# Attention's bf16 products in four strips of 32 columns, in a one-core transformer kernel

## The chip, the core and the metric

The kernel runs on one core of a Trainium2 chip. The metric is the device time of one execution in microseconds (us), the median of several runs. One execution was also taken by the hardware profiler; all rows below come from it. PE is the tensor engine's matmul side, PEld its weight loads, DVE the vector engine, ACT the scalar engine, POOL GpSimd, SP the engine that issues most DMAs.

## The reference, cut to what matters

Two layers over 8 sequences of 128 tokens with 256 channels; in the attention of the second layer the axes are swapped, so its "tokens" are the 256 channels (N), and its 128 features are 16 heads of 8. The part the change touches is this one:

```python
q = proj(Wq, bq, query).reshape(b, HD, H, n)      # HD = 8, H = 16, n = 256
k = proj(Wk, bk, key).reshape(b, HD, H, n)
v = proj(Wv, bv, value).reshape(b, HD, H, n)
q, k = rotary(q), rotary(k)
scores = jnp.einsum('bdhn,bdhm->bhnm', q, k) / np.float32(np.sqrt(HD))
prob = jax.nn.softmax(scores, axis=-1)
x = jnp.einsum('bhnm,bdhm->bdhn', prob, v)
out = jnp.einsum('oi,bin->bon', Wm, x.reshape(b, d_model, n)) + bm[None, :, None]
```

Before it stand a long convolution and a mixture of 32 experts, behind it a mixture of 8 experts. They aren't changed.

## The kernel before

q and k are held as sums of bf16 parts, stacked on the partitions: `KST` and `QST` (four places each, `b % 4`) carry 9 parts of 8 features, 72 rows (`NT`), for each of the 16 heads of a sequence, and three more rows for the maximum (75 rows, `SROWS`). For each of the 128 heads (8 sequences of 16), the kernel does this:

- `smax(H)`, line 997, makes the 256x256 scores with two bf16 products of a 72x128 stationary and a 72x256 moving operand, side by side in one PSUM bank, 4 or 5. DVE's `rowmax(H)`, line 1465, reduces the bank to row maxima `MX` (one TENSOR_REDUCE per head). `smax(H)` waits until `rowmax(H-2)` has freed its bank (`s_max`).
- After the last head of a sequence, DVE splits the negated maxima into three bf16 parts (`maxparts`, lines 1476 to 1480), PE transposes them (`maxturn`, line 1012), DVE copies them (`maxcopy`, line 1486), and SP writes them with three DMAs into three rows of `QST` (line 358, semaphore `mrow_in`).
- `scores(G)`, line 1046, makes the transposed scores of two heads with the maximum subtracted: four bf16 products of a 75x128 stationary and a 75x256 moving operand into two banks. ACT takes the exponential of both banks at once (line 682) into `PX`.
- `values(Q, m)`, line 1061, multiplies the probabilities of four heads by V, in fp32: four products with a stationary operand of 32 columns each, `PS[32 * j:32 * j + 32, 6, 0:L]`, so four heads stand side by side in the columns of the array. The profile shows each fp32 product as two matmuls.

PE, DVE and ACT each run a list written out by hand, and semaphores hold them together. There are 64 steps G, 8 for each sequence. PE's step is: scores(G), one smax, values, another smax (two in the first four steps), and, at fixed places in a sequence, transposes and projections over the full 128 columns: `back` (line 1078, at steps 2 and 3 of the next sequence), `maxturn` (step 4), `outturn` (line 1086, step 5), `project` (line 1091, step 6), `xturn` (line 1098, step 7); in the first sequence two projections at line 1111 and a `maxturn` instead. 20 heads' smax come ahead of the first step (`EARLY`), so the list of heads runs out at G = 51, and the last 12 steps hold only scores, values and the full-width work. A `maxturn` belongs to the next sequence; its scores can only start when the three DMAs have landed.

Of the kernel before, what the change touches and what calls it, by code (L numbers as in the profile page):

```python
# [30 lines left out]
B, S, L = 8, 128, 256  # L31
P = 128
# [11 lines left out]
NPLACE = 4  # L44
# [7 lines left out]
NT = 9 * HD  # L52
SROWS = NT + 3
# [4 lines left out]
def build(nc, x, ctx_in, g_xattn, g_ffn, ssm, dskip, gate_w, wgu, wdn, wsgu, wsdn, enc,  # L58
          wq, bq, wk, bk, wv, bv, wm, bm, rw, wa, wb, out):
    es = ExitStack()  # L60
    with es:
# [56 lines left out]
        PS = es.enter_context(nc.psum_tensor("PS", [P, 8, 512], F32))  # L118
# [74 lines left out]
        KST = stacks(R1[:, 0:4096], (r2(8192, 2048), r2(0, 2048)))  # L193
        QST = stacks(R1[:, 4096:8192], (r2(10240, 2048), SAF[:, 0:2048]))
# [564 lines left out]
        def _(pe):  # L759
# [73 lines left out]
            for g in range(4):  # L833
                pe.wait_ge(z_done, NH)
                for i in range(4):
                    b, lb = 2 * g + i // 2, i % 2
                    last = pe.transpose(PS[:, 2 + g, i * P:i * P + P], OL[:, lb * B + b, :], IDF[:, :])
# [12 lines left out]
            for c in range(QC):  # L850
# [4 lines left out]
                for k in range(LB):  # L855
                    for i in range(2):
                        last = pe.transpose(PS[:, 6 + c % 2, (2 * k + i) * P:(2 * k + i + 1) * P],
                                            XN[:, 2 * c + i, k * P:k * P + P], IDF[:, :])
# [29 lines left out]
            for k in range(1, B):  # L888
                last = pe.matmul(PS[:, 1, k * E0:256], ONB[:, :], flat[:, 0:(B - k) * E0], start=False,
                                 stop=True, skip_group_check=True)  # L890
# [4 lines left out]
            for b in range(B):  # L895
                pe.wait_ge(oh_ok, b + 1)
                for e in range(E0):
                    k, eo = divmod(e, 2)
                    last = pe.matmul(PS[eo * SLOTC:eo * SLOTC + SLOTC, 0, k * 2:k * 2 + 2], OH[:, b, :, e],  # L899
                                     RH[:, b, :], start=(b == 0 and e < 2), stop=True, skip_group_check=True)  # L900
# [68 lines left out]
            for k in range(KT0):  # L969
# [3 lines left out]
                if 3 <= k < KT0 - TAIL + 3:  # L973
                    for b in range(B):
                        last = combine(k - 3, b)
# [11 lines left out]
            def smax(H):  # L987

                b, h = divmod(H, NH)
                if H == 0:  # L990
                    pe.wait_ge(qp_free, 2)
                if h == 0:
                    pe.wait_ge(st_in[b % NPLACE], 16 * 6 * (b // NPLACE + 1))
                if H >= 2:
                    pe.wait_ge(s_max, H - 1)
                for m in range(LB):
                    last = pe.matmul(PS[:, 4 + H % 2, m * L:m * L + L], QST[b % NPLACE][0:NT, h, m * P:m * P + P],  # L997
                                     KST[b % NPLACE][0:NT, h, :], start=True, stop=True)
                last.then_inc(s_pe, 1)


# [16 lines left out]
            for b in range(B):  # L1018
                for k in range(KT0 - TAIL, KT0):
                    last = combine(k, b)  # L1020
# [12 lines left out]
            def scores(G):  # L1033

                b, g = divmod(G, UN)
                if g == 0:
                    pe.wait_ge(mrow_in, 48 * (b + 1))
                if G == 0:
                    pe.wait_ge(qp_free, QC - 1)
                if G == 1:  # L1040
                    pe.wait_ge(mo_x, QC)
                if G >= 2:
                    pe.wait_ge(p_ok, G - 1)
                for hh in range(2):
                    for m in range(LB):
                        last = pe.matmul(PS[:, 2 * (G % 2) + hh, m * L:m * L + L],  # L1046
                                         KST[b % NPLACE][0:SROWS, 2 * g + hh, m * P:m * P + P],
                                         QST[b % NPLACE][0:SROWS, 2 * g + hh, :], start=True, stop=True)
                last.then_inc(st_pe, 1)

            def values(Q, m):
# [62 lines left out]
            for b in range(B):  # L1114
                for g in range(UN):
                    G = b * UN + g
# [80 lines left out]
            for u in range(2 * E1):  # L1197
                c, e = divmod(u, E1)
                pe.wait_ge(ae_ok, u + 1)
                for t in range(4):  # L1200

                    last = pe.matmul(PS[:, 2 * c + t // 2, (t % 2) * L:(t % 2) * L + L],  # L1202
                                     AE[:, u % 2, t * P:t * P + P], WB[:, e, :],
                                     start=(e == 0 and t % 2 == 0), stop=True, skip_group_check=True)
# [469 lines left out]
```

## Time and profile before

| | us |
|---|---|
| runs | 513.22, 513.88, 515.10 (median 513.88) |
| profiled execution | 509.36, of which the span of its instructions is 507.6 |
| PE busy in the span | 429.1 (85%), weight loads 255.0 beside it |
| DVE busy | 300.3 (59%) |
| ACT busy | 144.0 (28%) |
| POOL busy | 140.6 (28%) |
| attention, from the first of lines 997, 1046 and 1061 to their last | 286.5 to 426.6 |

The profile page counts a matmul as busy until its modelled end, and matmuls overlap in the engine's pipeline. So the price of a matmul in a stream is the distance between starts, not its duration, which is longer. A timeline row merges neighbours of one line: its start, the stretch that the group covers, and the count.

### The profile page before, as it was taken

Reading aid. Unit: us, or ns where it says so; the run is one execution under the profiler, and the core shown is the slowest. Engines: PE = TensorE matmul, PEld = TensorE weight load, DVE = VectorE, ACT = ScalarE, POOL = GpSimd, SP = SyncE. Lnnn points to the kernel's source line nnn. Section 1 sums busy time; section 2 is a strip of 40 time slices with the busy share of each in tenths; the row PEclk is TensorE's granted clock in tenths of the full one; section 3 lists DMA queues with packets and bytes.
Section 4 is the critical chain, followed back from the end, with each engine's and each line's share of the span. In section 5 each row is a group of like instructions: output and inputs, shape, how many; then the busy total and the mean of one; then the engine's idle time right before and its main releaser. Section 6 shows DMA issues by size and latency. Waiting matters only on the chain.

```text
span 507.6 us, 7313 instructions
## 1 busy us (share of the span) xinstructions
PE 429.1 (85%) x2723; PEld 255.0 (50%) x2723; DVE 300.3 (59%) x663; ACT 144.0 (28%) x267; POOL 140.6 (28%) x210
## 2 busy tenths in 40 slices
PE   2179997599988999899645657999999989899996
PEld 2144544465934667557422214455555545465554
DVE  1858998867115565753354496988988833323212
ACT  2120110125041121110000002766777776221110
POOL 0856688600076512600211411001122231110000
PEclk9689999569598999989987755999999998899999
DMA  7791000020038677720517417554440000000101
GB/s 199 237 267 35 31 32 31 1 83 12 1 115 246 206 221 223 231 59 2 165 52 138 101 53 137 97 121 81 96 96 4 3 3 1 1 1 0 43 1 41
DMA packets 51052, 44.00 MB, mean 87 GB/s; under 512 B 5157, under 2 KB 49737, under 8 KB 51017
## 3 DMA queue, kind: packets, MB, share of 16 engines
q1 hardware_dynamic: 48304, 40.78, 30.7%
q0 software_dynamic: 800, 2.36, 1.4%
q10 hardware_dynamic: 1912, 0.39, 0.4%
q8 instruction: 22, 0.36, 0.3%
q14 instruction: 14, 0.11, 0.1%
HBM read 36.88 MB, written 6.45 MB: 85 GB/s over the span
## 4 chain that ended last, share of the span: by engine, by line
PE 65%; DVE 13%; issue 11%; DMA 3%; ACT 3%; POOL 2%; SPq 1%; DVEq 0%; POOLq 0%; ACTq 0%
PE PS L1202 6%; PE PS L1061 6%; PE PS L1165 6%; PE PS L997 6%; PE PS L875 5%; PE PS L958 5%; PE PS L1046 4%; DVE MX L1465 3%; PE PS L899 3%; PE PS L799 3%; PE PS L801 3%; PE PS L800 3%; DVE XN L1248 3%; PE PS L921 3%; PE PS L942 2%
## 5 line engine op out<-in xcount | busy, mean ns | idle before, releaser
L1465 DVE TENSOR_REDUCE MX<-PS 128x2 f32<-128x512 f32 x128 | 84.6, 686 | 12.4 <-PE PS L997 11.4
L682 ACT ACTIVATE R<-PS 128x1024 f32<-128x1024 f32 x64 | 65.4, 1024 | 38.6 <-PE PS L1046 38.2
L997 PE MATMUL PS<-R 72*128 72x256 bf16 x192 | 40.8, 304 | 7.4 <-DVE MX L1465 7.4
L958 PE MATMUL PS<-R 128*128 128x256 bf16 x384 | 45.1, 274 | 0.8 <-DVE R L1441 0.8
L419 POOL TENSOR_TENSOR RSB<-RSA,MH 128x2 f32<-128x2 f32 (+2 forms) x20 | 14.2, 712 | 105.9 <-issue 73.2
L958 PEld LDWEIGHTS PS<-R 128*128 128x128 bf16 x384 | 37.9, 99 | 9.2 <-issue 3.8
L1061 PE MATMUL PS<-R 128*32 128x256 f32 x512 | 41.1, 394 | 1.4 <-ACT R L692 1.0
L507 POOL DMA_INDIRECT R<-rows_d,IX x16 | 15.6, 974 | 75.5 <-DVE WS L1447 37.5
L1202 PE MATMUL PS<-WG,R 128*128 128x256 f32 x128 | 33.0, 404 | 1.3 <-DVE R L1630 1.2
L542 POOL TENSOR_TENSOR X<-X,R 128x256 f32<-128x256 f32 x8 | 5.8, 728 | 95.3 <-ACT R L705 95.3
L1437 DVE TENSOR_SCALAR R<-PS,WS 128x256 bf16<-128x256 f32 x16 | 7.7, 484 | 41.3 <-PE PS L942 41.3
L1630 DVE TENSOR_TENSOR R<-PS,R 128x512 f32<-128x512 f32 x16 | 11.0, 690 | 35.4 <-ACT R L749 35.4
L1046 PE MATMUL PS<-R 75*128 75x256 bf16 x192 | 30.3, 281 | 1.9 <-DMA R<-MR 1.8
L443 POOL TENSOR_TENSOR R<-R 128x1024 f32<-128x1024 f32 x16 | 30.2, 1900 | 5.0 <-PE PS L801 4.9
L1165 PE MATMUL PS<-CTX,WG 128*128 128x512 f32 x64 | 31.5, 616 | 0.0
L997 PEld LDWEIGHTS PS<-R 72*128 72x128 bf16 x192 | 14.6, 103 | 32.5 <-DVE MX L1465 22.3
L1248 DVE TENSOR_SCALAR XN<-X,MV,RS 128x256 f32<-128x256 f32 x32 | 22.0, 724 | 13.1 <-POOL RS L423 13.0
L1202 PEld LDWEIGHTS PS<-WG,R 128*128 128x128 f32 x128 | 24.1, 198 | 7.7 <-issue 2.9
L875 PE MATMUL PS<-CTX,SHW 128*128 128x512 f32 (+1 forms) x48 | 26.6, 715 | 0.0
L653 ACT ACTIVATE TH<-PS 128x176 f32<-128x176 f32 x16 | 5.1, 318 | 70.0 <-PE PS L921 70.0
L921 PE MATMUL PS<-WG,R 128*64 128x352 f32 x128 | 23.8, 496 | 0.0
L1328 DVE TENSOR_TENSOR R<-PS,R 128x1024 f32<-128x1024 f32 x16 | 19.6, 1223 | 5.4 <-PE PS L801 4.8
(229 smaller groups left out, 727.5 us busy)
## 6 DMA issues: line engine op xcount, KB each, us to landing
WG<-in_L_ffn_w_gate_up_dram SPq DMA_DIRECT2D x16, 704.0 KB, 5.7
WD<-in_L_ffn_w_down_dram SPq DMA_DIRECT2D x16, 352.0 KB
R<-kparts_d SPq DMA_DIRECT2D x24, 192.0 KB
R<-qparts_d SPq DMA_DIRECT2D x18, 192.0 KB
R<-kpad_d SPq DMA_DIRECT2D x1, 2048.0 KB, 8.0
kparts_d<-SA SPq DMA_DIRECT2D x4, 384.0 KB, 2.5
qparts_d<-WD SPq DMA_DIRECT2D x4, 384.0 KB, 4.1
SA<-qparts_d SPq DMA_DIRECT2D x6, 192.0 KB
```

Of the source, the lines that this page charges most:

```text
L443: pool.tensor_tensor(KV[:, h % 4, :].rearrange("p (k j i) -> p k j i", j=HD, i=HD), head.unsqueeze(3).to_broadcast([P, LB * B, HD, HD]), h ...
L682: act.activation(PX[:, G % 4].rearrange("p h m n -> p (h m n)"), PS[:, 2 * (G % 2):2 * (G % 2) + 2, :].rearrange("p a n -> p (a n)"), ACT. ...
L875: last = pe.matmul(PS[0:m, 4 - 2 * (u % 2) + half, :], SHW[:, k, half * SH + f0:half * SH + f0 + m], XNT[:, k, n2 * 512:n2 * 512 + 512], s ...
L921: last = pe.matmul(PS[eo * SLOTC:eo * SLOTC + SLOTC, 4, 0:2 * INTER], XB[:, k % 2, j, eo * SLOTC:eo * SLOTC + SLOTC], WG[:, (2 * k + eo) % ...
L958: last = pe.matmul(place(b), OHT[:, k % NO, b * P:b * P + P], Y[:, k % NO, s, :], start=(k == 0 and s == 0 and b % 2 == 0), stop=True, ski ...
L997: last = pe.matmul(PS[:, 4 + H % 2, m * L:m * L + L], QST[b % NPLACE][0:NT, h, m * P:m * P + P], KST[b % NPLACE][0:NT, h, :], start=True, ...
L1046: last = pe.matmul(PS[:, 2 * (G % 2) + hh, m * L:m * L + L], KST[b % NPLACE][0:SROWS, 2 * g + hh, m * P:m * P + P], QST[b % NPLACE][0:SROW ...
L1061: last = pe.matmul(PS[32 * j:32 * j + 32, 6, 0:L], V32[:, b % 2, m, 4 * q + j, :], PX[:, (2 * Q + j // 2) % 4, j % 2, m, :], start=(m == 0 ...
L1165: last = pe.matmul(PS[:, 4 + u % 2, :], WA[:, e, k, :], XNT[:, k, c * 512:c * 512 + 512], start=(k == 0), stop=(k == 1))
L1202: last = pe.matmul(PS[:, 2 * c + t // 2, (t % 2) * L:(t % 2) * L + L], AE[:, u % 2, t * P:t * P + P], WB[:, e, :], start=(e == 0 and t % 2 ...
L1248: ins = dve.tensor_scalar(XN[:, b, :], X[:, b, :], MV[:, b, 0:1], RS[:, b:b + 1], ALU.subtract, ALU.mult)
L1465: dve.tensor_reduce(MX[:, H % NH, :], PS[:, 4 + H % 2, :].rearrange("p (m n) -> p m n", m=LB), AX, ALU.max).then_inc(s_max, 1)
```

## The change

Each bf16 product of lines 997 and 1046, with a stationary operand of 128 columns, is issued as four products with 32 columns each. They have the same moving operand, and write partitions 0 to 31, 32 to 63, 64 to 95 and 96 to 127 of the same bank and columns as the one product did. The same numbers are computed, the semaphores and the order are the same; only the last of each run of products signals.

```diff
                 for m in range(LB):
-                    last = pe.matmul(PS[:, 4 + H % 2, m * L:m * L + L], QST[b % NPLACE][0:NT, h, m * P:m * P + P],
-                                     KST[b % NPLACE][0:NT, h, :], start=True, stop=True)
+                    for j in range(4):
+                        q0 = m * P + 32 * j
+                        last = pe.matmul(PS[32 * j:32 * j + 32, 4 + H % 2, m * L:m * L + L],
+                                         QST[b % NPLACE][0:NT, h, q0:q0 + 32], KST[b % NPLACE][0:NT, h, :],
+                                         start=True, stop=True)
                 last.then_inc(s_pe, 1)
...
                     for m in range(LB):
-                        last = pe.matmul(PS[:, 2 * (G % 2) + hh, m * L:m * L + L],
-                                         KST[b % NPLACE][0:SROWS, 2 * g + hh, m * P:m * P + P],
-                                         QST[b % NPLACE][0:SROWS, 2 * g + hh, :], start=True, stop=True)
+                        for j in range(4):
+                            k0 = m * P + 32 * j
+                            last = pe.matmul(PS[32 * j:32 * j + 32, 2 * (G % 2) + hh, m * L:m * L + L],
+                                             KST[b % NPLACE][0:SROWS, 2 * g + hh, k0:k0 + 32],
+                                             QST[b % NPLACE][0:SROWS, 2 * g + hh, :], start=True, stop=True)
                 last.then_inc(st_pe, 1)
```

All orders below are PE's. The first place is in the steady part, in the second sequence, around its first `back`. Each row gives line, operation, output and inputs, columns of the stationary operand by those of the moving one, and the count. Before:

```order
217 L997 MATMUL PS<-R 128x256 x2
218 L1046 MATMUL PS<-R 128x256 x4
219 L997 MATMUL PS<-R 128x256 x2
220 L1061 MATMUL PS<-R 32x256 x4
221 L997 MATMUL PS<-R 128x256 x2
222 L1078 MATMUL PS<-IDF,R 128x128 x4
223 L1046 MATMUL PS<-R 128x256 x4
```

The same place in the changed kernel, where the old lines 997, 1046, 1061 and 1078 are 999, 1051, 1066 and 1083:

```order
217 L999 MATMUL PS<-R 32x256 x8
218 L1051 MATMUL PS<-R 32x256 x16
219 L999 MATMUL PS<-R 32x256 x8
220 L1066 MATMUL PS<-R 32x256 x4
221 L999 MATMUL PS<-R 32x256 x8
222 L1083 MATMUL PS<-IDF,R 128x128 x4
223 L1051 MATMUL PS<-R 32x256 x16
```

Nothing moved. Four times as many products stand in each row of scores and smax, and the width changes at another place: before on both sides of `values` (row 220), now on both sides of `back` (row 222).

The second place is at the start of attention, ahead of the first steps. Before:

```order
175 L958 MATMUL PS<-R 128x256 x12
176 L997 MATMUL PS<-R 128x256 x34
177 L1012 MATMUL PS<-IDB,MS 96x128
178 L997 MATMUL PS<-R 128x256 x6
179 L1046 MATMUL PS<-R 128x256 x4
```

And in the changed kernel, with `maxturn` now at line 1015:

```order
175 L958 MATMUL PS<-R 128x256 x12
176 L999 MATMUL PS<-R 32x256 x136
177 L1015 MATMUL PS<-IDB,MS 96x128
178 L999 MATMUL PS<-R 32x256 x24
179 L1051 MATMUL PS<-R 32x256 x16
```

Here, too, the order stands, with two more changes of width around the `maxturn`. In the whole program 512 products become 2048.

## Rows read from the trace of the kernel before

**Rows 1.** The page's first lines: busy time by engine.

```profile
span 507.6 us, 7313 instructions
...
PE 429.1 (85%) x2723; PEld 255.0 (50%) x2723; DVE 300.3 (59%) x663; ACT 144.0 (28%) x267; POOL 140.6 (28%) x210
```

**Rows 2.** Busy time by stretch: attention's fourth sequence, its last steps, and two parts.

```profile
core 0: us, PE busy (x) PEld busy (x) DVE busy (x) ACT busy (x) POOL busy (x), PEclk, DMA share, GB/s
...
356.60:371.30 14.70, 14.66 (x148) 8.37 (x151) 13.02 (x30) 10.87 (x20) 2.57 (x8) 1.00 0.43 84
...
407.00:427.00 20.00, 18.05 (x184) 8.96 (x181) 4.89 (x20) 16.19 (x28) 5.62 (x15) 1.00 0.01 3
371.00:379.20 8.20, 8.20 (x85) 4.49 (x82) 7.57 (x22) 5.91 (x9) 1.32 (x5) 1.00 0.75 144
379.20:385.30 6.10, 5.99 (x57) 3.29 (x57) 5.05 (x10) 4.57 (x9) 1.13 (x3) 1.00 0.04 8
```

**Rows 3.** Timeline of PE, full clock: start, stretch, what, count.

```profile
start us, us, engine line op out<-in xcount [idle before <-releaser]
...
372.80 0.64 PE L1061 MATMUL PS<-R 128*32 128x256 f32 x8
...
373.60 0.60 PE L1046 MATMUL PS<-R 75*128 75x256 bf16 x4
374.03 0.38 PE L997 MATMUL PS<-R 72*128 72x256 bf16 x2
374.35 0.64 PE L1061 MATMUL PS<-R 128*32 128x256 f32 x8
374.92 0.39 PE L997 MATMUL PS<-R 72*128 72x256 bf16 x2
375.15 0.60 PE L1078 MATMUL PS<-IDF,R 128*128 128x128 f32 x4
375.59 0.60 PE L1046 MATMUL PS<-R 75*128 75x256 bf16 x4
```

**Rows 4.** Timeline of PE's weight loads, there and where values stands twice.

```profile
373.93 0.21 PEld L997 LDWEIGHTS PS<-R 72*128 72x128 bf16 x2
374.35 0.16 PEld L1061 LDWEIGHTS PS<-R 128*32 128x32 f32 x8 [0.21 <-issue]
374.92 0.11 PEld L997 LDWEIGHTS PS<-R 72*128 72x128 bf16 x2 [0.41 <-DVE MX L1465]
...
425.92 0.62 PEld L1061 LDWEIGHTS PS<-R 128*32 128x32 f32 x16 [0.77 <-ACT R L682]
```

**Rows 5.** Timeline of PE where two calls of values stand together.

```profile
425.95 1.07 PE L1061 MATMUL PS<-R 128*32 128x256 f32 x16 [0.56 <-ACT R L692]
426.95 0.39 PE L1146 MATMUL PS<-RW,CTX 128*128 128x8 f32 x2
```

**Rows 6.** Timeline of PE in the last steps, `back` right behind values.

```profile
419.06 0.66 PE L1078 MATMUL PS<-IDF,R 128*128 128x128 f32 x4
419.55 0.60 PE L1046 MATMUL PS<-SA,R 75*128 75x256 bf16 x4
420.09 0.64 PE L1061 MATMUL PS<-R 128*32 128x256 f32 x8
420.66 0.61 PE L1046 MATMUL PS<-SA,R 75*128 75x256 bf16 x4
```

**Rows 7.** Timeline of DVE from a sequence's first step to its maxturn.

```profile
373.80 0.69 DVE L1465 TENSOR_REDUCE MX<-PS 128x2 f32<-128x512 f32 x1 [0.19 <-PE PS L997]
...
377.34 0.69 DVE L1465 TENSOR_REDUCE MX<-PS 128x2 f32<-128x512 f32 x1 [0.20 <-PE PS L997]
...
379.08 0.19 DVE L1480 TENSOR_TENSOR MS<-MXR,MS 128x32 bf16<-128x32 f32 x1
379.19 0.68 DVE L1465 TENSOR_REDUCE MX<-PS 128x2 f32<-128x512 f32 x1
```

**Rows 8.** Timeline of all engines from maxturn to the next sequence's scores.

```profile
379.32 0.12 PEld L1012 LDWEIGHTS PS<-IDB,MS 128*96 128x96 bf16 x1 [0.32 <-DVE MS L1480]
...
380.39 0.21 DVE L1486 COPY MR<-PS 96x128 bf16<-96x128 bf16 x1
...
384.81 0.38 PE L1098 MATMUL PS<-IDF,XN 128*128 128x128 f32 x2
...
385.27 0.33 PEld L1046 LDWEIGHTS PS<-R 75*128 75x128 bf16 x4 [0.32 <-DMA R<-MR]
```

**Rows 9.** PE sequencer's semaphore instructions ahead of and behind sixteen loads and matmuls.

```profile
L1059 PEldq EVENT_SEMAPHORE  x1: 51/51/51, 425.8 to 425.8; - x1
...
L1144 PEldq EVENT_SEMAPHORE  x1: 51/51/51, 426.0 to 426.0; - x1
```

**Rows 10.** Line 899, 64-column products: duration min/median/max, first and last start, forms.

```profile
L899 PEld LDWEIGHTS PS<-RH,R x256: 185/203/226, 122.9 to 137.2; 128*64 128x64 bf16 x128
L899 PE MATMUL PS<-RH,R x256: 248/248/271, 122.9 to 137.2; 128*64 128x2 bf16 x128
```

**Rows 11.** Timeline at attention's start, ahead of the first step.

```profile
288.05 3.07 DVE L1465 TENSOR_REDUCE MX<-PS 128x2 f32<-128x512 f32 x5
...
289.38 0.39 PE L997 MATMUL PS<-R 72*128 72x256 bf16 x2 [0.20 <-DVE MX L1465]
```

## The prediction, made before the changed kernel ran

> **What bounds the kernel now.** I read the page's engine line first [rows 1]: PE is busy for 85% of the span, DVE for 59%. The change touches attention alone, so the next view is the busy time by stretch [rows 2]. In eight steady steps (356.6 to 371.3, a sequence takes 14.7 us) PE is busy for 14.66 of 14.70 us at the full clock of 2.4 GHz, DVE for 13.02, ACT for 10.87. So PE sets the pace, but DVE is only 1.7 us behind. The timeline of PE says what this busy time is [rows 3]. Four products of line 1046 take 374.03 - 373.60 = 0.43 us from start to start, 0.108 each; the 0.38 to 0.60 us in the rows is the modelled length with the pipeline's tail. Around `values` the sum is larger than its products. From the smax at 374.03 to the one at 374.92 are 0.89 us, in which two bf16 products and one call of values ran. What two calls of values cost in a row is seen at 425.95 [rows 5]: sixteen matmuls and the way to the next line take 426.95 - 425.95 = 1.00 us, eight and that way 374.92 - 374.35 = 0.57. The difference, 0.43, is eight matmuls alone, that is two batches of four at 0.215. So 0.89 - 0.22 - 0.43 = 0.24 us per call of values are neither bf16 products nor values' own. They are the way into the 32-column form and out of it: the weight loads before them wait 0.21 and 0.41 us, "for issue" or for a reduction that was long done [rows 4].
>
> **What is removed: the changes of width around values.** In the changed kernel smax, scores and values all have 32 columns. If a change of width costs the 0.24 us, a steady step loses it.
>
> **What is added: changes of width around the full-width work.** `back`, `maxturn`, `outturn`, `project` and `xturn` stood between full-width products for free: four transposes take 375.59 - 375.15 = 0.44, 0.11 each [rows 3]. The nearest row to the new neighbours is at the end of attention, where `back` stands right behind values [rows 6]: its four transposes take 419.55 - 419.06 = 0.49, that is 0.05 more, since their first load is exposed. With that, a visit costs 0.24 + 0.05 = 0.29 us. A sequence has six of them.
>
> **What is added: three more products and loads for each old one.** Four strips of 32 columns need as many array columns as one product of 128. Whether they run side by side at the bf16 pace is the crux, and no row before shows it. Lower bound: values runs four strips in 0.215 us for 4-byte elements and two passes a product [rows 5], and this is no slower than strips of a full-width product; line 1046 needs 0.108 for its 256 columns [rows 3]. By that a quartet costs 0.108, the price of before. Their loads are hidden likewise: values' eight loads lie within 0.16 us of the first matmul's start, the second four beside the first four's 0.215 us of work [rows 3, 4]. Upper bound: 0.215 a quartet, if a strip streams at values' pace whatever its type. I take 0.108, since this is the same operand read and the same columns, and values shows that strips don't queue behind each other. Below nothing there is no gain: the strips pass the same 256 moving columns.
>
> More instructions have to be issued: a steady step goes from 32 loads and matmuls to 80, or 19 ns each at a step of 374.35 - 372.80 = 1.55 us [rows 3]. The lines nearest to this: 512 of them ran in 14.3 us at line 899, 28 ns each [rows 10], which only says that 28 ns can be had. PE's sequencer passed a semaphore instruction at 425.8 and the next at 426.0, and between the two sixteen loads and sixteen matmuls went by [rows 5, 9]: at most 0.3 us, allowing for the rounding, or 9 ns each. So issue costs nothing, hidden behind the 0.108 us of each quartet (eight instructions, 72 ns at most). If the supply in a long run were 28 ns instead, a quartet would cost 0.22.
>
> **The sum.** A step's saving is not the time's: DVE and a DMA are close. Take a sequence in two parts.
>
> First part, from scores of step 0 to `maxturn`: PE saves 5 x 0.24 = 1.20 and pays for two visits of `back`, 0.58, so 0.62 net. But DVE is busy for 7.57 of 8.20 us here [rows 2], and its waits for smax are 0.19 and 0.20 [rows 7]; the rest is small gaps between its dependent steps. Then `maxturn` already waits 0.32 for DVE [rows 8]. So at most 0.39 of the 0.62 can be had. The entry to `maxturn` is hidden in its wait.
>
> Second part, from `maxturn` at 379.3 to the next scores at 385.3: the copy of the maxima at 380.39 stands behind two reductions on DVE, then the three DMAs land and release the scores at 385.27 [rows 8]. This stretch has a fixed length. PE saves 3 x 0.24 = 0.72 and pays 3 x 0.29 for `outturn`, `project` and `xturn`, and about 0.1 to leave `maxturn`: 0.25 more work. It waits 0.35 between the starts of `xturn`'s last transpose and the scores, less 0.11 for that transpose: 384.81 + 0.11 to 385.27, 0.24 to spare. This covers it.
>
> That gives -0.39 for each of six sequences, -2.3. The first sequence runs in part at half clock (1.2 GHz) and behind DVE; I put it at -0.2. Ahead of the first step, PE waits 0.20 of each head's 0.60 us for DVE's reduction (five reductions in 3.07 us) [rows 11], so nothing changes. In the last 12 steps nine have a visit right behind values and change width as often as before; three save 0.24, 0.7 together, but ACT works for 16.19 of 20.00 us there [rows 2], so I take 0.3. Products' last strips start up to 0.02 us later than the one did, which adds about 0.3 on the way through DVE and ACT. The sum is -2.3 - 0.2 - 0.3 + 0.3 = -2.5 us. The profiled execution would go from 509.36 to 506.9, and the median of the runs, 4.5 above it, from 513.9 to 511.4.
>
> **The rivals.** *The weights of a strip can't be loaded behind its own running product.* Then each quartet shows its load. Where values starts from idle, its loads start at 425.92 and its matmuls at 425.95, 0.03 us later [rows 4, 5]. In the sequence's sum PE would have 32 + 16 x 2 = 64 quartets, so 64 x 0.03 = 1.9 us more, against 8 x 0.24 - 5 x 0.29 = 0.5 saved and 0.24 of spare time: about +1.1 a sequence, +7 for six, +1 for the beginning and the last steps. Median 522. For it: no row shows bf16 strips; against it: the loads of values [rows 4], which start within the first batch. The Trainium skill, "TensorE: Matmul & The Clock Gate", Part 3, says that a weight load overlaps running matmuls only where its row group differs; here the row groups are the same. By that rule it would be this 522. The trace doesn't agree for fp32 strips, as values' second four loads have the same rows as the matmuls that they run beside.
>
> *Slower, on the other side: the strips' pace is 0.215 us a quartet,* because a strip reads its operand at values' pace, or loads come one after another (4 x 0.03), or the instructions come at line 899's 28 ns. Place: every quartet of scores and smax from the first step on. Price: 0.107 x 8 = 0.86 a steady step, less 0.06 saved. It decides as soon as a quartet takes more than 0.108 + 0.004: 64 quartets x 0.005 is the 0.3 to 0.4 us that a sequence can gain. 48 steps x 0.8 = 38, and 12 last steps with 4 quartets x 0.107 = 0.43 add 4, where ACT hides some. Median 555. For it: this is the only measured pace of four strips. Against it: values' matmul moves 4-byte elements. The skill's page "TensorEngine Tiling (Array Packing)", Restrictions and Gotchas, says that column tiling excludes the fast weight load, which would make the loads longer; no row here shows a bf16 load of 32 columns.
>
> *The change doesn't do what it says: strips run one after the other.* A quartet would take 0.43, +0.33 x 8 a step, and the time some 650. Values' four run together [rows 3], so this is remote.
>
> *All of PE's saving gets through,* since DVE's waits shrink more than I allow: 0.5 a sequence in place of 0.39, the last steps 0.7, and the first sequence 0.5. Then -4, median 509.9.
>
> **How the numbers follow.** The forecast (quartet 0.108, saving cut by DVE) has 0.50, and alone it spans 510.4 to 513.4; within it, half lies beyond -0.5% of 513.9, that is below 511.3. All of the saving gets through: 0.13. Loads shown, or another small cost of a quartet up to 0.03 us: 0.22. Quartets at 0.215 or a short supply of instructions: 0.13; one after the other: 0.02. The range that holds 8 in 10 reaches from 509.0 to 523.0. A measurement of this kernel can tell about 0.5% from no change. Faster by more than that: 0.25 + 0.13 = 0.38. Slower: 0.13 + 0.02 and most of the 0.22, so 0.33. Within: 0.29.
>
> **What would show it.** In the changed trace, four smax or scores strips should start within 0.03 us and the next four 0.108 us after them; 0.13 would be the first rival, 0.215 the second. The weight loads around values should no longer wait 0.21 and 0.41 us, those around `back` should. DVE's waits for smax in the first part should be nearly gone, `maxturn`'s wait longer than 0.32, and the time from `maxturn` to the next scores should still be 5.9 us. The sequence should take 14.3 us, not 14.7. If the clock falls in attention's steady part, or PE stands between quartets for its instructions, the forecast is wrong for a reason that no row shows.

## The result and the profile after

| | before | changed |
|---|---|---|
| median of 20 runs each, us | 513.88 | 510.13 |
| ratio to before, 95% interval | | 0.9945 [0.9921, 0.997] |
| profiled execution / span, us | 509.36 / 507.6 | 508.69 / 506.9 |
| PE busy, us | 429.1 | 427.3 |

The changed kernel is faster by 0.55%, with an interval of 0.3% to 0.8%, that is 1.5 to 4.1 us. The medians stand 3.75 us apart, more than the 2.8 us of the ratio, because they hold every execution, while the ratio leaves out slow ones, at a lower clock or over 1.5% above the fastest of their kernel (here two of the changed kernel's twenty, 515.65 and 515.92, with which its mean is still 0.48% below). The two profiled executions differ by 0.7 only, since the part ahead of attention, which has the same program in both kernels, happened to be 2.5 us longer in the second: attention's first reduction starts at 287.45 us before and at 289.98 after. In further traces of these two kernels it starts between 289.22 and 291.75. The page's first lines of the changed kernel answer to [rows 1]:

```profile
span 506.9 us, 10385 instructions
...
PE 427.3 (84%) x4259; PEld 264.0 (52%) x4259; DVE 299.1 (59%) x663; ACT 144.1 (28%) x267; POOL 140.7 (28%) x210
```

Three thousand more instructions, and PE is busy 1.8 us less. Next the timeline of PE in the changed kernel (start, stretch, what, count), at the place of [rows 3] and on to the next visit of `back`. A quartet is the four strips that stand for one old product:

```profile
372.09 0.44 PE L1103 MATMUL PS<-IDF,XN 128*128 128x128 f32 x2
372.46 0.62 PE L1051 MATMUL PS<-R 75*32 75x256 bf16 x16
...
374.30 0.40 PE L999 MATMUL PS<-R 72*32 72x256 bf16 x8
...
374.96 0.39 PE L999 MATMUL PS<-R 72*32 72x256 bf16 x8
375.19 0.61 PE L1051 MATMUL PS<-R 75*32 75x256 bf16 x16
375.62 0.28 PE L999 MATMUL PS<-R 72*32 72x256 bf16 x4
...
378.37 0.39 PE L999 MATMUL PS<-R 72*32 72x256 bf16 x8
378.69 0.66 PE L1083 MATMUL PS<-IDF,R 128*128 128x128 f32 x4
379.27 0.51 PE L1051 MATMUL PS<-R 75*32 75x256 bf16 x12
```

Sixteen strips of scores take 375.62 - 375.19 = 0.43 us: four quartets at 0.108, the price of the four wide products before. From smax to smax around `values` are 374.96 - 374.30 = 0.66, where it was 0.89: the 0.23 are gone. Around `back` they have come: 378.69 - 378.37 = 0.32 for two quartets worth 0.22, and 379.27 - 378.69 = 0.58 for four transposes worth 0.44, together 0.24. The weight loads there, answering to [rows 4]:

```profile
373.68 0.43 PEld L1051 LDWEIGHTS PS<-R 75*32 75x32 bf16 x16
...
378.69 0.42 PEld L1083 LDWEIGHTS PS<-IDF,R 128*128 128x128 f32 x4 [0.21 <-issue]
379.27 0.34 PEld L1051 LDWEIGHTS PS<-R 75*32 75x32 bf16 x16 [0.17 <-issue]
```

Sixteen loads follow one another for 0.43 us, as long as the sixteen matmuls beside them: each quartet's loads run beside the quartet ahead of it. The waits "for issue" of 0.21 and 0.17 now stand around `back`. Over a whole sequence the loads wait 0.4 us at `back`'s line 1083 and 0.2 at values' line; in the kernel before it was none at `back` and 1.7 at values. Groups of loads over a sequence, changed kernel first (busy, mean ns of one, idle before them):

```profile
L1066 PEld LDWEIGHTS PS<-R 128*32 128x32 f32 x64 | 1.8, 109 | 0.2
L1083 PEld LDWEIGHTS PS<-IDF,R 128*128 128x128 f32 x8 | 0.8, 140 | 0.4 <-issue 0.4
```

and the kernel before:

```profile
L1061 PEld LDWEIGHTS PS<-R 128*32 128x32 f32 x64 | 1.3, 108 | 1.7 <-issue 1.7
L1078 PEld LDWEIGHTS PS<-IDF,R 128*128 128x128 f32 x8 | 0.9, 140 | 0.0
```

The stretches of the changed kernel, answering to [rows 2]: first and second part of a steady sequence, and all behind the last exponential.

```profile
core 0: us, PE busy (x) PEld busy (x) DVE busy (x) ACT busy (x) POOL busy (x), PEclk, DMA share, GB/s
358.29:366.63 8.34, 8.31 (x209) 5.82 (x208) 8.05 (x22) 6.27 (x11) 1.91 (x8) 1.00 0.75 142
366.63:372.46 5.83, 5.83 (x127) 3.71 (x128) 4.72 (x9) 4.49 (x8) 0.97 (x3) 1.00 0.05 12
...
425.20:506.90 81.70, 73.88 (x290) 44.14 (x282) 24.26 (x77) 15.76 (x35) 5.90 (x17) 0.98 0.04 13
```

The first part (scores of step 0 to `maxturn`) takes 8.34 us and DVE is busy for 8.05 of it. Its timeline (two of DVE's runs of reductions; the others are like them in this, and the last row is a weight load) has no wait of DVE for PE left, where [rows 7] had them:

```profile
359.39 2.54 DVE L1470 TENSOR_REDUCE MX<-PS 128x2 f32<-128x512 f32 x4
...
363.99 1.34 DVE L1470 TENSOR_REDUCE MX<-PS 128x2 f32<-128x512 f32 x2
...
366.63 0.12 PEld L1015 LDWEIGHTS PS<-IDB,MS 128*96 128x96 bf16 x1 [0.32 <-DVE MS L1485]
```

DVE is the bound of this part now, as PE still waits for it at `maxturn`, as long as before, 0.32. The second part is PE's: 5.83 of 5.83 us busy. The kernel before, at the same places (timelines of PE, its loads and DVE):

```profile
364.70 0.26 PE L1012 MATMUL PS<-IDB,MS 128*96 128x128 bf16 x1
...
370.30 0.42 PEld L1046 LDWEIGHTS PS<-R 75*128 75x128 bf16 x4
370.39 0.69 DVE L1465 TENSOR_REDUCE MX<-PS 128x2 f32<-128x512 f32 x1 [0.20 <-PE PS L997]
...
370.41 0.60 PE L1046 MATMUL PS<-R 75*128 75x256 bf16 x4
```

So it had 379.32 - 370.41 = 8.91 us in the first part and 370.41 - 364.70 = 5.71 in the second; the scores there, unlike those of the next sequence in [rows 8], waited for no DMA. The change is -0.57 and +0.12: a steady sequence goes from 14.63 to 14.17 us, measured from exponential to exponential. Both are the usual lengths; some sequences are up to about 0.5 longer in either kernel.

### The profile page after: what moved, and what is told of

It is laid out like the page before. It is cut to its first block, busy times and chain, and to the rows that moved or that the text cites. A ratio compares the mean times of both kernels' runs of the same rounds, so it can differ in the third digit from the quotient of the medians.

```text
span 506.9 us, 10385 instructions
## 1 busy us (share of the span) xinstructions
PE 427.3 (84%) x4259; PEld 264.0 (52%) x4259; DVE 299.1 (59%) x663; ACT 144.1 (28%) x267; POOL 140.7 (28%) x210
## 4 chain that ended last, share of the span: by engine, by line
PE 65%; DVE 14%; issue 12%; DMA 3%; ACT 2%; POOL 2%; SPq 0%; DVEq 0%; POOLq 0%; ACTq 0%
PE PS L1207 6%; PE PS L1170 5%; PE PS L1051 5%; PE PS L999 5%; PE PS L958 5%; PE PS L875 5%; PE PS L1066 5%; DVE MX L1470 3%; PE PS L799 3%; PE PS L899 3%; PE PS L800 3%; PE PS L801 3%; DVE XN L1253 3%; PE PS L921 3%; PE PS L942 2%
## 5 line engine op out<-in xcount | busy, mean ns | idle before, releaser
L1470 DVE TENSOR_REDUCE MX<-PS 128x2 f32<-128x512 f32 x128 | 83.3, 686 | 10.4 <-PE PS L999 9.1
L999 PE MATMUL PS<-R 72*32 72x256 bf16 x768 | 42.8, 309 | 7.3 <-DVE MX L1470 7.1
L958 PE MATMUL PS<-R 128*128 128x256 bf16 x384 | 46.8, 280 | 0.8 <-DVE R L1446 0.8
L1066 PE MATMUL PS<-R 128*32 128x256 f32 x512 | 39.6, 384 | 1.8 <-ACT R L692 1.4
L1051 PE MATMUL PS<-R 75*32 75x256 bf16 x768 | 31.1, 283 | 1.6 <-DMA R<-MR 1.6
L999 PEld LDWEIGHTS PS<-R 72*32 72x32 bf16 x768 | 18.9, 102 | 25.8 <-DVE MX L1470 18.0
L1170 PE MATMUL PS<-CTX,WG 128*128 128x512 f32 x64 | 30.3, 595 | 0.0
L875 PE MATMUL PS<-CTX,SHW 128*128 128x512 f32 (+1 forms) x48 | 24.7, 669 | 0.0
L1051 PEld LDWEIGHTS PS<-R 75*32 75x32 bf16 x768 | 18.0, 98 | 10.2 <-issue 4.3
```

Source lines behind the costliest of these rows:

```text
L875: last = pe.matmul(PS[0:m, 4 - 2 * (u % 2) + half, :], SHW[:, k, half * SH + f0:half * SH + f0 + m], XNT[:, k, n2 * 512:n2 * 512 + 512], s ...
L958: last = pe.matmul(place(b), OHT[:, k % NO, b * P:b * P + P], Y[:, k % NO, s, :], start=(k == 0 and s == 0 and b % 2 == 0), stop=True, ski ...
L999: last = pe.matmul(PS[32 * j:32 * j + 32, 4 + H % 2, m * L:m * L + L], QST[b % NPLACE][0:NT, h, q0:q0 + 32], KST[b % NPLACE][0:NT, h, :], ...
L1051: last = pe.matmul(PS[32 * j:32 * j + 32, 2 * (G % 2) + hh, m * L:m * L + L], KST[b % NPLACE][0:SROWS, 2 * g + hh, k0:k0 + 32], QST[b % NP ...
L1066: last = pe.matmul(PS[32 * j:32 * j + 32, 6, 0:L], V32[:, b % 2, m, 4 * q + j, :], PX[:, (2 * Q + j // 2) % 4, j % 2, m, :], start=(m == 0 ...
L1170: last = pe.matmul(PS[:, 4 + u % 2, :], WA[:, e, k, :], XNT[:, k, c * 512:c * 512 + 512], start=(k == 0), stop=(k == 1))
```

## The experiments

**The changed kernel and the one before, again.** The same two programs. They give the spread of all that follows. The diffs below are against the changed kernel, and `...` stands for lines left out. The expectations weigh two theories. Theory W says that the gain comes from changes of width that are gone. Rival S says that strips themselves are cheaper than one wide product.

> The changed kernel once more, beside the others of this group, to see how much of its gain repeats. Both theories expect the same: ratio 0.991 to 0.998 to the kernel before (the first 20 runs gave 0.9945), a steady sequence (from one set of scores with its three DMAs to the next) of 14.17 us, where the kernel before has 14.62, and no gain outside attention.

Measured: 508.38 against 513.63, ratio 0.9914 [0.9882, 0.9947]; steady sequence 14.17 to 14.31.

> The kernel before, as one of the compared kernels, for a second trace of it. In the first two traces of the changed kernel attention (first smax to last values) took 138.2 and 138.5 us against 140.1, and the part behind it, whose program is the same, 79.5 and 79.3 against 80.9, with 3.4 us at half clock in place of 6.8. If these 1.4 us belong to the single trace of before, this one shows 79.4 with one stretch of half clock; if they belong to the change, 80.5 or more with two. Ratio 0.997 to 1.003.

Measured: 512.76, ratio 0.9998 [0.9975, 1.0021]; steady sequence 14.63 at its shortest, like the first. The part behind attention took longer than in the first trace, not less, with more of it at half clock; what that says of the change is taken up further below.

> The changed kernel a third time, on the same chip as the others of this group. Ratio 0.990 to 0.996, a steady sequence 14.17 us.

Measured: 509.81, ratio 0.9945 [0.9913, 0.9977]; steady sequence 14.17. Three comparisons of the changed kernel agree. So do the traces: the six sequences behind the first take 87.6 and 88.0 us together in the two traces before, and 85.0, 85.4 and 85.0 in the three after. The traces also show where the rest of the time lies. One stretch of each runs from the first reduction of attention to the end of its first sequence, the other from the last exponential to the end (columns as above). The kernel before, in its second trace:

```profile
289.20:329.10 39.90, 30.03 (x168) 12.16 (x168) 34.15 (x67) 11.17 (x15) 7.92 (x7) 0.66 0.39 78
427.10:511.70 84.60, 76.91 (x290) 45.75 (x284) 24.27 (x77) 15.70 (x35) 5.90 (x17) 0.93 0.04 13
```

The changed kernel, in its first execution:

```profile
290.00:330.20 40.20, 29.97 (x510) 13.80 (x510) 34.31 (x67) 11.20 (x16) 7.88 (x7) 0.66 0.39 79
```

and in the third:

```profile
291.80:333.00 41.20, 30.25 (x510) 14.30 (x510) 34.16 (x67) 11.36 (x16) 7.85 (x7) 0.67 0.39 77
428.00:508.00 80.00, 72.17 (x290) 42.95 (x282) 24.26 (x77) 15.71 (x34) 5.90 (x17) 1.00 0.04 14
```

The start of attention, at the same clock share of 0.66, is 0.3 us longer in the changed kernel (40.20 to 39.90), and 1.3 in the third. The part behind attention, whose program is the same in both kernels, is 80.0 to 84.6 us long, with the clock share going from 1.00 to 0.93.

**Only smax in strips.** The second hunk of the change (scores) undone. Smax and values are narrow and scores wide, so a step keeps one pair of changes of width, now around scores, and `back`, between them, adds none.

```diff
-                        for j in range(4):
-                            k0 = m * P + 32 * j
-                            last = pe.matmul(PS[32 * j:32 * j + 32, 2 * (G % 2) + hh, m * L:m * L + L],
...
+                        last = pe.matmul(PS[:, 2 * (G % 2) + hh, m * L:m * L + L],
...
```

> Only the row-maximum products (old line 997) in four strips; scores stay at 128 columns. Theory W (the gain is changes of width that are gone): a step has one change into the 32-column form, now ahead of the first smax, and one out of it, now behind the second, or ahead of back and the others. That is one pair a step, as in the kernel before, so a sequence of 14.6 us and a ratio of 0.997 to 1.003. Rival S (strips themselves are cheaper than one product of 128 columns, or their loads hide better): half of the products are strips, so half of the gain, 14.4 us and about 0.9975, with quartets closer than 0.109.

Measured: 513.36, ratio 0.9993 [0.9961, 1.0025]; steady sequences 14.43 to 14.69. PE's timeline:

```profile
376.98 0.40 PE L999 MATMUL PS<-R 72*32 72x256 bf16 x8
377.21 0.61 PE L1064 MATMUL PS<-R 128*32 128x256 f32 x8
377.64 0.39 PE L999 MATMUL PS<-R 72*32 72x256 bf16 x8
377.97 0.61 PE L1049 MATMUL PS<-R 75*128 75x256 bf16 x4
378.51 0.40 PE L999 MATMUL PS<-R 72*32 72x256 bf16 x8
```

Around values nothing is lost any more: 377.21 - 376.98 = 0.23 and 377.64 - 377.21 = 0.43. Around scores 377.97 - 377.64 = 0.33 is 0.11 more than two quartets, and 378.51 - 377.97 = 0.54 is 0.11 more than four wide products. The loss has gone to the place where the width now changes, at 0.22 instead of 0.24 a pair. So it isn't bound to values or to fp32.

The ratio is theory W's, but the usual sequence of 14.44 is nearer to rival S's 14.4 than to W's 14.6. The prices above account for it: eight pairs at 0.22 in place of 0.24 are 0.16 of the 0.19 gained, and two smax quartets take 0.23, 0.115 each, so the strips aren't cheaper. The first sequence was 42.0 us long in this trace, 2.1 more than in the second trace of before, and used up what the others gained. The half clock ended 32.1 us behind the first reduction here and 29.2 there, which is a part of it; the rest isn't shown.

**Only scores in strips.** The first hunk undone instead: smax is wide, scores and values are narrow, so a step has two pairs of changes.

```diff
-                    for j in range(4):
-                        q0 = m * P + 32 * j
-                        last = pe.matmul(PS[32 * j:32 * j + 32, 4 + H % 2, m * L:m * L + L],
...
+                    last = pe.matmul(PS[:, 4 + H % 2, m * L:m * L + L], QST[b % NPLACE][0:NT, h, m * P:m * P + P],
...
```

> Only the scores products (old line 1046) in four strips; smax stays at 128 columns. Theory W: two pairs of changes a step in place of one, 8 x 0.23 = 1.9 us more a sequence, so 16.4 us, and 64 x 0.23 = 15 us more in all, less where ACT or DVE sets the pace: 523 to 529, ratio 1.02 to 1.03. Rival S: half of the gain, ratio 0.9975, as for the smax products alone.

Measured: 521.71, ratio 1.0158 [1.0119, 1.0196]. The trace is read in a further run of the same kernel:

> Only the scores in strips, once more, for its trace. The first four runs gave 1.0158. From the traces of the smax-only kernel a pair of changes between bf16 products of either width costs 0.20 us (0.09 in, 0.10 out, 0.01 for the load that shows), and one around values 0.23. Theory W: 16 changes more a sequence, 8 x 0.20 = 1.6 us more than 14.6 less the slack of the two DVE and DMA waits, so 15.7 to 16.2 us a sequence. Rival S: 14.4.

Measured: 521.88, steady sequence 15.98. PE's timeline of a step:

```profile
382.50 0.62 PE L1048 MATMUL PS<-R 75*32 75x256 bf16 x16
383.05 0.39 PE L997 MATMUL PS<-R 72*128 72x256 bf16 x2
383.38 0.64 PE L1063 MATMUL PS<-R 128*32 128x256 f32 x8
383.95 0.39 PE L997 MATMUL PS<-R 72*128 72x256 bf16 x2
```

Each of the four kinds of neighbour has its 0.10 to 0.14 us: 0.55, 0.33, 0.57, and 0.32 to the next scores, in place of 0.43, 0.22, 0.43 and 0.22. A step pays for two pairs, 0.47. The scores' strips are those of the changed kernel, yet this kernel is 8 us slower than the one before. By rival S it should have had half of the gain. The loss is smaller than in theory W's 523 to 529 us: eight further pairs are 1.8 us of PE's work a sequence, but the sequence grew by 1.35. `maxturn` no longer waits its 0.32 for DVE; where the rest went isn't shown.

**Strips of 64 columns.** Two strips for each product, in smax likewise: not so many instructions, but another width than values'.

```diff
-                        for j in range(4):
-                            k0 = m * P + 32 * j
-                            last = pe.matmul(PS[32 * j:32 * j + 32, 2 * (G % 2) + hh, m * L:m * L + L],
+                        for j in range(2):
+                            k0 = m * P + 64 * j
+                            last = pe.matmul(PS[64 * j:64 * j + 64, 2 * (G % 2) + hh, m * L:m * L + L],
...
```

> Both kinds of products in two strips of 64 columns. Theory W: 64 is a third form beside values' 32 and the full 128. values keeps its pair of changes (0.23), and each of the six visits of full-width work in a sequence gets one (0.25), so about +1.5 us a sequence, 16.1, and +9 to +11 us in all, ratio about 1.02. Rival S: the gain of strips stays, or shrinks to a part, ratio 0.994 to 1.0.

Measured: 519.9, ratio 1.0132 [1.0098, 1.0165]; steady sequence 15.98. PE's timeline:

```profile
380.91 0.39 PE L999 MATMUL PS<-R 72*64 72x256 bf16 x4
381.23 0.64 PE L1066 MATMUL PS<-R 128*32 128x256 f32 x8
381.80 0.41 PE L999 MATMUL PS<-R 72*64 72x256 bf16 x4
...
383.36 0.41 PE L999 MATMUL PS<-R 72*64 72x256 bf16 x4
383.70 0.66 PE L1083 MATMUL PS<-IDF,R 128*128 128x128 f32 x4
384.29 0.52 PE L1051 MATMUL PS<-R 75*64 75x256 bf16 x6
```

Smax to smax around values is 0.89 again, and around `back` there are 0.34 + 0.59, another 0.27. Being in strips is no help: a change from 64 to 32 columns costs as much as one from 128. The kernel is 6.8 us slower than the one before by its ratio, where theory W gave 9 to 11; rival S's 0.994 to 1.0 is out.

**The combine products in strips, too.** Here the supply of instructions is tested by a long run of strips. Ahead of attention, line 958 puts the experts' results together with 128-column bf16 products; now each is four strips.

```diff
                 for s in range(3):
-                    last = pe.matmul(place(b), OHT[:, k % NO, b * P:b * P + P], Y[:, k % NO, s, :],
+                    for j in range(4):
+                        t0 = b * P + 32 * j
+                        last = pe.matmul(place(b)[32 * j:32 * j + 32, :], OHT[:, k % NO, t0:t0 + 32], Y[:, k % NO, s, :],
...
```

> The changed kernel, and in the mixture of experts ahead of attention the combine products (line 958, 384 bf16 products 128 by 256) in four strips of 32 as well, so 24 quartets, 192 loads and matmuls, come in a row. If PE is supplied with instructions fast enough, a quartet takes 0.109 us here too, and only two more changes of width per group of 24 are paid, 13 x 0.2 to 0.25 = 3 us, half of it hidden by PE's waits there: 1 to 3 us more than the changed kernel. If the supply runs out in a long row (28 ns an instruction was the best that a long row had shown), a quartet takes up to 0.22 us and the kernel is 30 to 40 us slower.

Measured: 513.05, ratio 1.0005 [0.998, 1.0031]. PE's timeline:

```profile
178.85 2.80 PE L960 MATMUL PS<-R 128*32 128x256 bf16 x96
181.58 0.42 PE L932 MATMUL PS<-IDF,AS 128*88 128x128 f32 x2
```

24 quartets take 181.58 - 178.85 = 2.73 us with the way out, 0.11 each; 192 loads and matmuls in it are 14 ns each. The supply holds for 192 in a row, and issue isn't a cost of the strips. Attention's usual sequence is the same (14.17). The kernel is still 0.6 to 0.9% above the changed one, 3 to 4 us. Much of it stands in the traces: the run at 178.85 and the next at 184.50 start 5.65 us apart, those of the changed kernel at 178.76 and 184.17 are 5.41 apart. That is 0.24 a run, again one pair of changes of width. The first ten runs are evenly spaced in both traces, so it makes 2.2 us by the tenth. The rest isn't shown.

**All full-width work of attention in strips.** If a visit costs 0.24, removing every visit gains it. Plain fp32 products by the identity stand in place of the transposes, at values' price of 0.215 for a block of 128 by 128 instead of 0.11.

```diff
+            def strips(dst, src, rhs):
+                for j in range(4):
+                    last = pe.matmul(dst[32 * j:32 * j + 32, :], src[:, 32 * j:32 * j + 32], rhs, start=True, stop=True)
+                return last
...
-                    last = pe.transpose(PS[:, 7, q * P:q * P + P], OTS[:, b % 2, q, n * P:n * P + P], IDF[:, :])
+                    last = strips(PS[:, 7, q * P:q * P + P], OTS[:, b % 2, q, n * P:n * P + P], IDF[:, :])
```

and `outturn`, `xturn`, `project`, `maxturn` and the two projections of the first sequence likewise.

> Everything that PE does in attention's steps in strips: back, outturn, project, xturn, maxturn and the two last projections too, as plain products by the identity (fp32, two passes) in place of transposes. No change of width is left. Theory W: a visit loses 0.25 us of changes, but a transposed 128x128 block costs 0.21 in place of 0.11: back +0.17 each, outturn and xturn -0.04 each, project -0.4, maxturn -0.1. Sum for PE -0.3 a sequence, of which the first part (scores to maxturn) gets +0.3 and the second at most -0.2, as the DMAs of the maxima land 5.7 us behind maxturn: 14.2 to 14.4 us a sequence against 14.17, ratio 0.990 to 1.000 to the kernel before. Rival S (changes of width cost nothing; strips are cheaper): the second pass of the transposes alone is added, 4 x 2 x 0.1 + 0.4 = 1.2 us a sequence, 15.4.

Measured: 520.75, ratio 1.0173 [1.0141, 1.0205]. This missed: no more than 1.000 was expected. The profiled execution, the fastest at 515.18, shows a part of why: a hole inside one call of `back`, with no semaphore in it (timeline of PE's loads),

```profile
336.19 0.88 PEld L1010 LDWEIGHTS PS<-IDF,R 128*32 128x32 f32 x31
338.47 0.11 PEld L1010 LDWEIGHTS PS<-IDF,R 128*32 128x32 f32 x1 [1.40 <-issue]
```

and scores that wait for the maxima's DMAs (waits of the loads: total in us, times, longest):

```profile
PEld PS L1060 <- DMA R<-MR: 3.7, 3, 1.9
```

The fastest execution can't show what the median has beyond it, so the cause is shown in part only.

**The same, but with back at full width.** `back` holds the most such blocks (eight a sequence), so its four transposes stay as they are.

> The same, but back keeps its full-width transposes, so two visits a sequence still change width. Theory W: PE has 0.6 us less to do between maxturn and the next scores, but the DMAs bound this part at about 5.7 us in place of 5.83: 13.9 to 14.1 us a sequence, ratio 0.988 to 0.994 to the kernel before. Rival S: 0.4 us more work for PE, 14.6.

Measured: 510.21, ratio 0.9932 [0.9905, 0.9959]. The ratio is as expected, the sequences aren't: three took 13.60 to 13.78 us, 0.4 to 0.6 less than the changed kernel's 14.17, two took 14.43 and 14.69, where 13.9 to 14.1 was expected. The sequence of 14.69 has a hole again inside one call, on the helper's line (timeline of loads):

```profile
381.00 0.25 PEld L1010 LDWEIGHTS PS<-IDF,R 128*32 128x32 f32 x9
382.17 0.12 PEld L1010 LDWEIGHTS PS<-IDF,R 128*32 128x32 f32 x4 [0.92 <-issue]
```

and at one place, behind the first sequence, the scores wait 1.8 us for the maxima's DMAs. So these visits can be taken away and a sequence gains by it, but not every one does, and the median is the changed kernel's.

**The copy of the maxima one reduction earlier.** On the changed kernel, DVE's `maxcopy` stands behind the first instead of the second reduction. If the second part hangs on the DMAs, it gets shorter; if on PE's work, it doesn't.

```diff
-                    for _ in range(3 if b * UN + g < RISE else 2):
+                    for i in range(3 if b * UN + g < RISE else 2):
                         if q:
                             rowmax(q.pop(0))
+                        if i == 0 and g == NH - LEAD and b + 1 < B:
+                            maxcopy(b + 1)
                     if late:
                         late.pop(0)()
-                    if g == NH - LEAD and b + 1 < B:
-                        maxcopy(b + 1)
```

> The changed kernel with DVE's copy of the maxima ahead of the second of the two reductions of its step, in place of behind it, so the three DMAs start 0.6 us earlier. If DVE and the DMAs set the length from maxturn to the next scores (as the prediction had it, 5.9 us), this part shortens by up to 0.6 us, a sequence to 13.6, ratio to the kernel before about 0.985. If PE's own work sets it (5.83 us of products, transposes and changes of width, no wait in most sequences), nothing is won in those, 14.17, and only the waits of 0.1 to 0.25 us in some sequences go: ratio as the changed kernel's.

Measured: 509.57, ratio 0.9944 [0.9913, 0.9974]; steady sequence 14.22. The timeline of all engines shows the copy start 0.46 us behind `maxturn`, where it was 1.07:

```profile
367.81 0.26 PE L1015 MATMUL PS<-IDB,MS 128*96 128x128 bf16 x1
...
368.27 0.21 DVE L1491 COPY MR<-PS 96x128 bf16<-96x128 bf16 x1
...
373.68 0.12 PEld L1051 LDWEIGHTS PS<-R 75*32 75x32 bf16 x8 [0.17 <-issue]
```

The next scores still start 373.68 - 367.81 = 5.87 us behind `maxturn` and wait for the change of width alone. So in the usual sequence the second part is PE's own work.

**Both of the last two together.**

> The early copy, and outturn, project, xturn, maxturn and the last two projections in strips too; back stays at full width. PE has 0.6 us less between maxturn and the next scores, and the DMAs land earlier, so if both were near to each other this part goes to 5.2 us and a sequence to 13.6: 6 x 0.55 = 3.3 us less than the changed kernel, ratio 0.985 to 0.989 to the kernel before. If PE runs out of instructions at places (0.9 us once in attention in the trace of the kernel with the rest in strips), part of that is lost and the ratio is near 0.993.

Measured: 508.98, ratio 0.9924 [0.9887, 0.996]; five sequences of 13.9 to 14.6 us, where 13.6 was hoped for. The ratio lies between those of the changed kernel, 0.9914 and 0.9945, so no gain over it is shown. With the copy earlier, the scores behind the first sequence don't wait 1.8 us for the DMAs, and no hole of that size stands inside a call. In its best sequence PE is busy throughout, with DVE 1.1 us behind it:

```profile
357.50:371.40 13.90, 13.81 (x371) 9.98 (x363) 12.70 (x29) 10.45 (x18) 2.57 (x8) 1.00 0.47 91
```

## Why the prediction came out near, point by point

The forecast was 511.4 us, -2.5; measured are 510.13 and a ratio that makes -2.8 of 513.88. It falls in the range, and just beyond the 0.5% that parts "faster" (0.38 by the forecast) from "within" (0.29); the interval of 0.3% to 0.8% holds both. The two times are close partly by luck, because errors cancel.

- **The 0.24 us around values are the change of width.** Shown. They vanish with it (0.89 to 0.66), go to scores when only smax is narrow, double when only scores is, and stay for 64 columns against 32. The Trainium skill, "TensorEngine Tiling (Array Packing)", Tiling Modes, says that changing the tiling mode, not just the tile, drains the engine. The trace agrees that a change costs time, 0.22 to 0.24 us a pair.
- **A visit at full width costs 0.29.** Right in kind, a little less: 0.24 around `back`, 0.25 around `xturn` (372.46 - 372.09 = 0.37 for 0.22, and 372.09 - 371.77 = 0.32 for 0.22 on the way in). The 0.05 that I had added for an exposed load isn't there.
- **A quartet costs 0.108, loads hidden.** Right: 0.108 in attention and 0.11 in a run of 24. The upper bound of 0.215, values' pace, isn't the pace of bf16 strips. The rival that loads can't hide behind their own rows' matmuls is out: sixteen loads run beside sixteen matmuls of the same rows in 0.43 us. A bf16 load of 32 columns took 96 ns in the median, one of 128 columns 97, so narrow loads got no longer either. The Trainium skill, "TensorE: Matmul & The Clock Gate", Part 3, has the rule that a load overlaps running matmuls only where its row group differs. The trace doesn't agree for these column strips of equal rows. The same section also lets a load go ahead into the background weight buffer; whether that is what happens here, no run shows.
- **Issue costs nothing.** Right for the bf16 strips: 14 ns an instruction for 192 in a row.
- **DVE caps the first part, at 0.39.** The mechanism is right, as no wait of DVE for PE is left. The size was off: 0.57. I had taken the part from 371.0, but it begins with the scores at 370.41, and so left out the wait of 0.20 at 370.39. The three waits sum to 0.59. Over six sequences the missing 0.18 comes to 1.1 us.
- **The second part is fixed, and 0.24 of spare time covers PE's 0.25.** This step failed. I read it from the one sequence whose scores waited for a DMA [rows 8]. The usual sequence had 5.71 us, not 5.9, no such wait and no spare time, and went to 5.83; the earlier copy of the maxima wins nothing there. PE's bill is 3 x 0.24 saved, 3 x 0.25 paid and some 0.1 to leave `maxturn`, +0.13: it is seen in full. Together the usual sequence gains 0.46, not 0.39. All six gain 87.6 - 85.0 = 2.6 in the first trace of each kernel and 88.0 - 85.4 = 2.6 in the second, not 2.3.
- **`maxturn` waits longer than 0.32.** It didn't: PE and DVE both come earlier, and the wait is 0.32 as before.
- **First sequence -0.2, last steps -0.3, late strips +0.3.** The first two had the wrong sign. The first sequence is +0.3 or more (40.20 or 41.20 against 39.90; 39.55 in the first trace of before, where less of it ran at 1.2 GHz, clock share 0.70 against 0.66). Of the +0.3, the two projections at full width show about as much: from each to the scores behind it there are 1.52 and 0.86 us in the second trace of before, 1.68 and 1.05 in the first of the changed kernel, as a visit's way out is new there. In the third trace the half clock ended 32.1 us behind the first reduction instead of 29.1, and lay over the first projection (2.08 us in place of 1.74) and the scores behind it (1.04 in place of 0.62), and that is most of its further 1.0. The last twelve steps went from 18.87 to 18.96, +0.1, so nothing of PE's saving gets through; that ACT's work hides it (16.19 of 20.00 us busy before, [rows 2]) is argued, not tried. No run separates the late strips; part of the +0.3 and +0.1 may be theirs.
- **Attention as a whole.** From the first reduction to the start of the last exponential it takes 137.07 and 137.87 us in the two traces before, 135.26, 135.61 and 136.24 in the three after. The first pair makes -1.8. But its trace of before had less of the half clock; against 137.87, with a share of 0.66 in the first sequence like the other three (0.66 to 0.67), they are -2.6, -2.3 and -1.6. The forecast put all of its -2.5 here. The six sequences gained 0.3 more than it had, and the first sequence and the last steps came out 0.9 worse, of which the 0.3 set down for late strips may be a part: the errors cancel to half a microsecond or so.
- **Behind attention, nothing.** Here I had no term. Its last stretch is 83.0 and 84.6 us in two traces before, 81.7, 81.5 and 80.0 in three after. Of it, 6.8 and 10.2 us were at 1.2 GHz before while PE still had work, 3.4, 3.4 and none after. Nearly all of the difference follows from that, since 1 us at half the clock does the work of half a us: 83.0 - 3.4, 84.6 - 5.1, 81.7 - 1.7, 81.5 - 1.7 and 80.0 lie within 79.5 to 80.0. Whether the change lowers that share of time, or five traces happened to fall so, isn't settled. Against the change as its cause, the kernel with the combine products in strips had 6.8 us of it again, and the one with only `back` at full width 10.2 (85.6 us long). Attention alone, -1.6 to -2.6 us, lies within the measured 1.5 to 4.1.

## What to carry to other kernels

Count the changes of the stationary operand's width in PE's list, not the strips: four bf16 strips of 32 columns cost what one product of 128 does, and a way into another width and back out costs 0.22 to 0.25 us. Narrowing a wide product pays only where its neighbours are of the same width already, and it loses where it puts new changes in. Before the saving is called the time's, take the next engine's waits over the whole part, from its true first instruction, and in several sequences rather than the one that the eye fell on.

## What the runs showed of the hardware that I had not expected

PE's sequencer can stand for 0.9 to 1.4 us within a run of narrow fp32 products, with no semaphore in it. This was seen once in each of two traces with full-width work in strips; a third such kernel, the last one, shows none, nor does the run of 192 bf16 instructions. What sets it off isn't shown. A change from 64 to 32 columns costs as much as from 128 to 32. And the same program behind attention differs by 4.6 us (84.6 to 80.0) with the granted clock, in traces of these two kernels alone, which is more than the whole change brings.
